# Edge slots of two halves of 256 edges with a node tile each, in a graph attention, state-space and expert kernel

### What is the reference?

```
proj  = (x @ gat_w.T).reshape(n, 4, 64)
e     = leaky_relu(s_src[src] + s_tgt[tgt], 0.2)
exp_e = exp(e - max(e))
denom = segment_sum(exp_e, tgt)
agg   = segment_sum(proj[src] * (exp_e / denom[tgt])[:, :, None], tgt)     # dst is sorted
...
perm  = argsort(deg + deg_noise)                # rank of every node
y     = mamba(x[perm], ...)                     # scan over 6250 nodes, 16 states
h     = gate(h_local(agg), h_attn(x + y[inv]))
out   = experts(layer_norm(...))
```

### Which lines change?

Chunks have 256 edges. A slot is two of them, each with its own tile: two loads of a tile number on VectorE and on TensorE, two PSUM banks filled by two matmuls each, and two additions to the accumulator, the second after the first has finished. Both banks belong to every slot now, so that the sums of a slot wait for the additions of the slot before it. 416 slots are run. The 24 that fall away were beside the ranking, which takes two tiles a slot in the same balanced order, a large one with a small one. The slots beside the count, the start of the scan stage and the scan keep their number. The front of the kernel fetches seven tables of half the width in place of four.

```diff
-ES = -(-E // SC)
+HE = SC // 2
+HJ = HE // P
+ES = -(-E // HE)
-QT = 4
+QT = 7
-G_COUNT, G_RANK, G_INTRO, G_LEAD = 36, 92, 104, 5
+G_COUNT, G_RANK, G_INTRO, G_LEAD = 36, 68, 80, 5
...
+        def tile(eng, p, h):
+            at = p.i * (2 * p.body) + (2 * p.n + h)
+            return eng.value_load(tile_of[0:1, bass.ds(at, 1)], min_val=0, max_val=NT - 1)
+
         def add(dve, p):
             q = p.number
-            k = dve.value_load(tile_of[0:1, bass.ds(q, 1)], min_val=0, max_val=NT - 1)
-            at = ACC[:, bass.ds(k, 1), :].rearrange("p o d -> p (o d)")
+            at = [ACC[:, bass.ds(tile(dve, p, h), 1), :].rearrange("p o d -> p (o d)") for h in range(2)]
             if not early(q, 1):
                 dve.wait_ge(s["added"], q)
+            dve.wait_ge(s["summed_low"], q + 1)
+            nc.vector.tensor_tensor(at[0], at[0], pS[0], ALU.add).then_inc(s["added_low"], 1)
+            dve.wait_ge(s["added_low"], q + 1)
             dve.wait_ge(s["summed"], q + 1)
-            nc.vector.tensor_tensor(at, at, pS[p.n % 2], ALU.add).then_inc(s["added"], 1)
+            nc.vector.tensor_tensor(at[1], at[1], pS[1], ALU.add).then_inc(s["added"], 1)
...
         def spread(pe, p):
-            q, n = p.number, p.n
-            k = pe.value_load(tile_of[0:1, bass.ds(q, 1)], min_val=0, max_val=NT - 1)
+            n, k = p.n, [tile(pe, p, h) for h in range(2)]
             for j in range(NJ):
                 mm = nc.tensor.matmul(pX[:, j, :], OHT[:, n % RO, j * P:(j + 1) * P],
-                                      parts[:, bass.ds(k, 1), :].rearrange("p o c -> p (o c)"),
+                                      parts[:, bass.ds(k[j // HJ], 1), :].rearrange("p o c -> p (o c)"),
...
-            if not early(q, 2):
-                pe.wait_ge(s["added"], q - 1)
-            for j in range(NJ):
-                mm = nc.tensor.matmul(pS[n % 2], OH[:, n % (2 * GU), j, :], G[n // GU % 2][:, n % GU * NJ + j, :],
-                                      start=j == 0, stop=j == NJ - 1)
-            mm.then_inc(s["summed"], 1)
+            for h in range(2):
+                if not early(q, 1):
+                    pe.wait_ge(s["added" if h else "added_low"], q)
+                for j in range(HJ):
+                    at = h * HJ + j
+                    mm = nc.tensor.matmul(pS[h], OH[:, n % (2 * GU), at, :], G[n // GU % 2][:, n % GU * NJ + at, :],
+                                          start=j == 0, stop=j == HJ - 1)
+                mm.then_inc(s["summed" if h else "summed_low"], 1)
...
-            tile_at = [t for u in range(NT // 2) for t in (u, NT - 1 - u)] + [NT // 2]
+            tile_at = [0] + [t for k in range(1, NT // 2 + 1) for t in (NT - k, k)]
+            both_of = lambda q: (2 * (q - first) - 1, 2 * (q - first))
...
-                    if first <= q < first + NT:
-                        compare(q - first)
+                    for r in both_of(q):
+                        if 0 <= r < NT:
+                            compare(r)
...
-                    r = q - first - 1
-                    if 1 <= r < NT:
-                        add_up(r)
+                    for r in both_of(q - 1):
+                        if 1 <= r < NT:
+                            add_up(r)
```

### Where does the old version spend its time?

One profiled execution on the slowest core, in us unless ns is written; L12 is line 12 of the kernel. 1 busy time (PEld: TensorE's weight loads), 2 busy tenths in 40 slices (PEclk: granted clock), 3 DMA queues, 4 the chain that ended last, 5 costly groups with the idle time before them and its releaser, 6 DMA issues. The chain is left out here.

```text
span 4067.9 us, 60997 instructions
## 1 busy us (share of the span) xinstructions
PE 3000.8 (74%) x16306; PEld 2208.8 (54%) x16307; DVE 2667.3 (66%) x4225; ACT 2169.6 (53%) x4819; POOL 2626.7 (65%) x2119
## 2 busy tenths in 40 slices
PE   6465566517777787777878887778785688839998
PEld 5354445315555555555555555555553355538887
DVE  6576466526877887887887887887885578611111
ACT  2322367606666666666766766766664466512222
POOL 1688677776766777776777777777775467434443
PEclk8688667758999999999999989999888899969999
DMA  6333434454444444443444444444346334236765
GB/s 210 101 82 83 131 96 104 116 168 105 114 110 105 111 111 106 114 110 105 110 113 108 109 120 110 110 115 110 106 116 135 68 86 105 73 120 143 143 143 108
DMA packets 295784, 460.78 MB, mean 113 GB/s; under 512 B 59432, under 2 KB 217881, under 8 KB 295289
## 3 DMA queue, kind: packets, MB, share of 16 engines
q0 software_dynamic: 116320, 279.61, 28.7%
q1 hardware_dynamic: 179224, 178.73, 15.1%
HBM read 394.01 MB, written 63.43 MB: 112 GB/s over the span
## 5 line engine op out<-in xcount | busy, mean ns | idle before, releaser
L567 POOL DMA_INDIRECT el_g<-table,el_ix x1344 | 1532.4, 1140 | 623.0 <-issue 384.4
L683 PE MATMUL fl_ps<-el_g,el_oh 128*128 128x260 f32 x3520 | 1003.2, 433 | 223.4 <-DVE el_g L610 148.9
L683 PEld LDWEIGHTS fl_ps<-el_g,el_oh 128*128 128x128 f32 x3520 | 719.1, 215 | 360.2 <-DVE el_g L610 159.3
L567 POOL DMA_INDIRECT el_g<-table,eg_src x436 | 585.5, 1343 | 198.9 <-issue 126.8
L610 DVE TENSOR_TENSOR el_g<-el_g,fl_pw 128x1024 f32<-128x1024 f32 x440 | 534.4, 1214 | 30.2 <-issue 17.1
L643 ACT CAST el_oh<-fl_ptx 128x512 f32<-128x512 bf16 x444 | 255.3, 575 | 501.2 <-remote 333.4
L1124 DVE TENSOR_TENSOR_SCAN mb_h<-mb_dA,mb_zero,mb_dB 128x900 f32<-128x900 f32 x224 | 468.3, 2091 | 56.7 <-issue 32.7
L663 PE MATMUL fl_ptx<-el_ident,el_oht 128*128 128x128 bf16 x1776 | 190.8, 234 | 331.3 <-ACT el_sx L644 208.6
L1375 PE MATMUL fl_py<-mb_hc,ident 128*128 128x448 f32 x896 | 411.0, 583 | 0.4 <-issue 0.4
L1251 ACT ACTIVATE mb_dA<-mb_dt,mb_a 128x224 f32<-128x224 f32 x900 | 382.7, 475 | 35.7 <-issue 19.3
L663 PEld LDWEIGHTS fl_ptx<-el_ident,el_oht 128*128 128x128 bf16 x1776 | 140.3, 105 | 449.4 <-issue 404.3
(11 more groups left out here) (306 smaller groups left out, 5360.2 us busy)
## 6 DMA issues: line engine op xcount, KB each, us to landing
el_dst<-dst_rows SPq DMA_DIRECT2D x446, 128.0 KB
ex_w<-in_moe_W SPq DMA_DIRECT2D x56, 512.0 KB
el_g<-table,el_ix POOLq DMA_INDIRECT x1344
ex_x<-routed_x SPq DMA_DIRECT2D x56, 257.0 KB
el_g<-table,eg_src POOLq DMA_INDIRECT x436
mb_x<-sorted_x SPq DMA_DIRECT2D x30, 224.0 KB
table<-px_tr SPq DMA_DIRECT2D x7, 910.0 KB, 8.3
el_g<-in_x SPq DMA_DIRECT2D x7, 896.0 KB, 7.6
```

The source lines that it names most:

```text
L567: pool.indirect_dma_start(out=G[b // GU][:, b % GU * NJ + j, :], out_offset=None, in_=dram["table"], in_offset=bass.IndirectOffsetOnAxis(a ...
L683: mm = nc.tensor.matmul(pS[n % 2], OH[:, n % (2 * GU), j, :], G[n // GU % 2][:, n % GU * NJ + j, :], start=j == 0, stop=j == NJ - 1)
```

### How long did it take before?

| what | value |
|---|---|
| median of 3 runs | 4058.57 us |
| the profiled execution, its time / its span | 4069.65 us / 4067.9 us |
| busy share of TensorE / VectorE / ScalarE / GpSimd | 74% / 66% / 53% / 65% |
| slots beside the scan (about 985 to 3115 us) | 336 of 440 |
| addition to the accumulator (L620) | 440 of 417 ns |
| scaling of gathered rows (L610) | 440 of 1214 ns |
| ScalarE's edge work in a slot (L628, L633, L643, L644) | 722 + 630 + 575 + 247 ns |
| GpSimd's gathers in the scan stage (L567) | 1344 of 1140 ns, 384.4 us idle between them put down to issue |

### What happened to the run time?

New time over old: 1.0448, so slower.

The changed kernel took 4246.72 us (median of 10 runs, 4221.71 to 4254.24), the kernel before 4058.93 us beside it: a ratio of 1.0448, 95% interval 1.0423 to 1.0473. It is 4.5% slower.

What follows compares the result with a forecast made beforehand. VectorE, busy 327 of 400 us, was taken to bound the scan, and ScalarE the changed ranking. 4058 - 84 (ranking) + 125 (second addition) + 10 (alternation) + 10 (count) = 4119 us; predicted 4115, between 4030 and 4190.

Steps and rivals of the forecast that it cites:

- The alternation: Scan stage: sums now wait for an addition that stands behind a scan or a read-out; 10 us more.
- The second addition: Scan stage, VectorE: 0.46 us with its wait, 155 us for 336 slots, 80% of it on the path, 125 us more.
- the forecast's other side: VectorE's idle 18% absorbs most additions: scan pays only 40 us, ranking saves 100, about 4005 us; chance of faster 0.22.
- The ranking: Ranking stage: 24 slots of 9 us, limited by ScalarE, take 216 us for about 300 now; 84 us saved.
- The count: Slots beside the count: its 36 slots add about 10 us.
- The experts: Experts: untouched by the change, no cost.
- The prediction's scan: Scan stage, 336 slots before and after: 125 us for the second addition and 10 us for lost alternation.

### Why the direction was right and the size was wrong

The kernel became 188 us slower, where 56 us were forecast and 4190 us was the top of the range. The main cause is that the two PSUM banks no longer alternate between slots: with the banks alternating again and both additions and loads kept, the kernel took 1.0151 of the time before, where the change took 1.0448. That is 3.0%, or 121 us of 4059. Taken the other way, giving one addition a single bank raised 0.9826 to 1.0118, 119 us. A second cause of nearly the same size is the second tile number that VectorE loads in every slot. (By the 95% intervals, a difference of two of these ratios is uncertain by some 15 to 20 us.)

- *The alternation, put at 10 us.* This is the term that failed. The prediction saw that the sums would wait for an addition that stands behind a scan or a read-out, and gave it almost nothing. It weighed VectorE, busy 327 of 400 us in the scan stage, and GpSimd with 290, but not TensorE with 321, on which this wait falls. TensorE's sums had sat idle 149 us for the scaling of their own rows; after, 566 us for the first addition of the slot before. The order of TensorE's instructions is fixed, so what stands behind the sums starts later too: ScalarE's idle time before it copies the transposed one-hots out rose from 501 to 812 us, VectorE's before the products that feed the scan from 124 to 144 us, and GpSimd's wait for the sums from 167 to 520 us. How long the sums wait does not measure the cost: they waited 597 us with one addition from one bank (1.0118 of the time before) and 602 us with one tile number on both engines (1.0222), longer than in the change.

  The Trainium skill, Perfetto Trace Analysis, Optimizing Tensor Performance (Matmuls), asks that independent groups rotate through different banks so that emptying one overlaps the next group's matmuls. The runs agree: giving this up between slots cost 119 us (0.9826 to 1.0118, with one addition), 121 us (1.0151 to 1.0448, with two additions and two loads) and 163 us (0.9866 to 1.0267, with two additions and one load). Here there were still two banks, but none was free for the next slot.

- *The second addition, put at 125 us: 80% of 0.46 us in 336 slots.* The sum is near what the second addition with its tile number costs while banks alternate (0.9826 to 1.0151, 132 us), but by luck. With its tile number shared, the second addition starts 0.45 us after the first, as the prediction had it, and yet it costs only 0.4%, 16 us, which is within the noise: its 0.42 us in 336 slots are 141 us of work, and VectorE's idle time absorbs most of them, which was the mechanism of the forecast's other side. The second tile number costs 2.85%, 116 us, and the prediction left it out. Two loads hold VectorE's queue for about 1.3 us where the instruction before them runs 1.1, so the engine stands idle before the first addition: 152 us put down to issue with two loads, 52 with one. A register operation ahead of the second addition adds an estimated 39 us. In the kernels whose banks do not alternate, the tile number costs less, 1.0267 to 1.0448, 73 us, and the second addition more, 1.0118 to 1.0267, 60 us: the parts depend on the order in which they are taken away, so they are no exact shares of the 278 us that the scan stage grew by.

- *The ranking, put at 84 us saved.* Right in kind, somewhat small: the comparisons took 312 us and take 204, so 108 us are saved. The estimate of 9 us a slot was high; six scalings in 50 us are 8.3 us a slot. With alternating banks and one addition the comparisons took 195 us and the kernel 0.9826 of the time before, 71 us less; where the rest of the saving went is not shown, as that run was on another chip than the trace before.

- *The count, put at 10 us:* the first comparison begins 20 us later. *The experts, put at none:* the stretch behind the scan is 1.2 us longer.

By the measured stretches the change is 20 us more up to the first comparison, 108 less in the comparisons, 2 less from there to the scan, 278 more in the scan and 1 more behind it: 190 us, the difference of the two spans. The prediction's scan was 135 us of these 278.

### What carries over to other kernels?

Count buffers by who must be done before the next producer starts, not by how many there are: splitting one result over both banks of a pair takes the double buffering away, and in this kernel that cost some 120 us, where the extra addition with alternating banks cost 16 us, within the noise. A value loaded to a register in a loop takes time on the queue of the engine that loads it: here one load of 0.65 us fitted beside the instruction of 1.09 us ahead of it and two did not. Before a second operation is priced by its busy time, ask what its address costs, and whether the engine's idle time can take it.

### What did the runs show of the hardware that was not expected?

A tile number loaded to VectorE's registers took 302 ns for the load (median of 832) and, with the register operations around it, about 0.65 us of its queue, more than the 0.42 us addition it addressed. TensorE's loads are as long (299 ns, median of 840), yet with alternating banks and one addition its two loads left the scan stage at 2140 us, for 2142 before on another chip.

TensorE's granted clock was lower in the kernels in which its sums wait for the addition of the slot before. In the stretch 1000 to 1800 us it was 0.92 in the three kernels with alternating banks, as before the change, and the mean matmul of the sums, over the whole kernel, took 433 to 436 ns. In the four without alternation it was 0.88 to 0.90, lowest in the changed kernel, and the mean was 459 to 466 ns. The two levels of the clock are 1.2 and 2.4 GHz, and the same matmul took between 380 and 802 ns, so these stretches held more time at the lower level. For the sums of the changed kernel the 33 ns are 110 us of TensorE's time over 416 slots of eight matmuls (an estimate). No run holds the clock and changes the wait, so how much of the alternation's 121 us comes by the clock stays open.
